# Cross attention: the spreading of queries and keys issued behind the scores of the second head pair

### What does this kernel compute?

```python
qkv = x @ w_in.T + b_in
q, k, v = jnp.split(qkv, 3, axis=-1)          # reshaped to (n, t, H=8, d=8), t = 256
scores = jnp.einsum('bqhd,bkhd->bhqk', q, k) / jnp.sqrt(d)
scores = jnp.where(band[None, None], scores, neg)   # |query - key| <= 64
attn = jax.nn.softmax(scores, axis=-1)
o = jnp.einsum('bhqk,bkhd->bqhd', attn, v).reshape(n, t, e)
```

### Which lines change?

On TensorE the matmuls of the spreading are issued behind the second call of the scores, where they stood in front of it. On ScalarE the activation of the spreading is issued behind the exponentials of heads 0 and 1, where it stood in front of them. No instruction is added or removed.

```diff
@@ TensorE, one step of the pipeline
                     stage(turn_o, s - NORMALISE)
                     stage(turn_max, s - MAX)
                     stage(values, s - VALUES)
+                    scores(wait, base, s - SCORES, 2, live)
                     stage(spread, s - SPREAD)
-                    scores(wait, base, s - SCORES, 2, live)
                     stage(project, s - PROJECT)
                     stage(turn_back, s - BACK)
                     stage(project_out, s - OUT)
@@ ScalarE, one step of the pipeline
-            steps(act, [(exps, SCORES_T + 1, 2), (exps, SCORES_T + 1, 3), (spread, SPREAD), (exps, SCORES_T, 0), (exps, SCORES_T, 1),
+            steps(act, [(exps, SCORES_T + 1, 2), (exps, SCORES_T + 1, 3), (exps, SCORES_T, 0), (exps, SCORES_T, 1), (spread, SPREAD),
                         (project, PROJECT), (turn_back, BACK), (project_out, OUT), (mixed, MIX)])
```

### What did one profiled run look like?

How to read it: one execution, slowest core, us unless ns; L and a number is a source line. 1 busy time by engine, 2 the same in 40 slices (tenths; PEclk the granted TensorE clock), 3 DMA queues, 4 the chain that set the end, 5 groups by cost and what they waited for, 6 DMA issues and landing times. The chain is left out here.

```text
span 2301.2 us, 51371 instructions
## 1 busy us (share of the span) xinstructions
PE 2036.2 (88%) x17193; PEld 1634.9 (71%) x17344; DVE 1612.9 (70%) x4765; ACT 1126.2 (49%) x2882; POOL 1068.0 (46%) x1644
## 2 busy tenths in 40 slices
PE   6788888888895888888888849999999999999998
PEld 4576676667674555555555538888888888888887
DVE  2779889988985777777777645756565656565644
ACT  2576676666672666767666614322222222222222
POOL 0565655556562566666666626623222322222222
PEclk9899999999997899999999959999999999999999
DMA  6000001010001001000010012200000000000000
GB/s 184 23 2 20 29 29 38 11 39 29 11 29 51 16 28 33 30 27 27 30 34 27 23 62 78 74 19 10 19 11 19 10 19 11 19 10 19 1 19 10
DMA packets 54509, 68.04 MB, mean 30 GB/s; under 512 B 5120, under 2 KB 48512, under 8 KB 54112
## 3 DMA queue, kind: packets, MB, share of 16 engines
q1 hardware_dynamic: 52272, 61.01, 8.7%
q0 software_dynamic: 1536, 4.20, 0.5%
q10 hardware_dynamic: 528, 0.52, 0.1%
HBM read 48.94 MB, written 16.78 MB: 29 GB/s over the span
## 5 line engine op out<-in xcount | busy, mean ns | idle before, releaser
L377 POOL TENSOR_TENSOR g_lo<-g,g_hi 128x512 fp32r<-128x512 f32 x200 | 262.8, 1314 | 605.7 <-ACT g_hi L347 605.7
L1545 POOL TENSOR_SCALAR_AFFINE_SELECT probs<-probs 128x254 f32<-128x254 f32 (+1 forms) x1024 | 324.7, 353 | 225.4 <-ACT probs L1505 223.2
L1611 DVE CUSTOM_DVE_ANT_0 banded<-s_q,band_sb 128x192 f32<-128x192 f32 x1024 | 304.8, 354 | 116.6 <-PE s_q L1391 116.5
L498 DVE SCALAR_TENSOR_TENSOR g<-g,h_ps 128x512 f32<-128x512 f32 x200 | 137.3, 687 | 346.7 <-ACT g L351 343.4
L280 PE MATMUL h_ps<-xt_hi,w_hi 128*128 128x512 f32 x800 | 347.9, 435 | 4.2 <-DVE g L504 2.7
L347 ACT ACTIVATE g_hi<-g 128x512 fp32r<-128x512 f32 x200 | 126.4, 632 | 390.6 <-DVE g L504 355.1
L280 PE MATMUL h_ps<-xt_hi,w_lo 128*128 128x512 f32 x800 | 316.9, 396 | 0.0
L280 PE MATMUL h_ps<-xt_lo,w_hi 128*128 128x512 f32 x800 | 316.4, 395 | 0.0
L1505 ACT ACTIVATE probs<-s_k 128x384 f32<-128x384 f32 x512 | 223.0, 488 | 66.8 <-PE s_k L1396 58.0
L1043 ACT ACTIVATE prob<-s_ps,shift 128x64 f32<-128x64 f32 x512 | 152.5, 324 | 205.6 <-DVE shift L1137 205.6
L304 PE MATMUL y_ps<-w_hi,g_lo 128*128 128x256 f32 x800 | 228.8, 286 | 0.0
(11 more groups left out here) (204 smaller groups left out, 5145.3 us busy)
## 6 DMA issues: line engine op xcount, KB each, us to landing
x_res<-x SPq DMA_DIRECT2D x16, 512.0 KB, 3.9
x_in<-x SPq DMA_DIRECT2D x15, 512.0 KB, 4.4
x_res<-w_experts SPq DMA_DIRECT2D x13, 384.0 KB, 3.1
w_stage<-w_experts SPq DMA_DIRECT2D x12, 384.0 KB, 3.3
x<-x_sb SPq DMA_DIRECT2D x8, 512.0 KB, 2.9
xn<-xn_sb SPq DMA_DIRECT2D x8, 512.0 KB, 2.9
res<-x SPq DMA_DIRECT2D x32, 128.0 KB, 2.0
enc<-ctx_in SPq DMA_DIRECT2D x32, 128.0 KB, 2.2
```

The costliest lines, as they stand in the source:

```text
L377: pool.tensor_tensor(g_lo[u % 2][:], g[u % 2][:], g_hi[u % 2][:].bitcast(F32), ALU.subtract).then_inc(S["g_lo_ready"], 1)
L498: dve.scalar_tensor_tensor(gs, gs, 1.0, h1_ps[s % 2][:], ALU.add, ALU.mult).then_inc(S["silu_ready"], 1)
L1545: last = pool.affine_select(part, part, [[0, 2], [step, count]], ALU.is_ge, zero, base=least, channel_multiplier=-step)
L1611: last = dve.tensor_tensor_reduce(banded[h % 2][:, c], s_ps[h % 2][:, c], mask_in[:, c], scale=1.0, scalar=MASKED, op0=ALU.add, op1=ALU.ma ...
```

### What were the times without the change?

| | us |
|---|---|
| median of 3 runs | 2302.93 |
| lowest, highest | 2302.66, 2307.09 |
| the profiled execution's own time | 2302.83 |
| its span | 2301.2 |
| PE, DVE busy over the span | 2036.2, 1612.9 |
| ACT, POOL busy over the span | 1126.2, 1068.0 |
| 800 to 1300 us (500 us of cross attention): PE, DVE, ACT, POOL busy | 436.96, 386.84, 349.08, 317.96 |

### What did the forecast say?

It took a TensorE-VectorE loop in the cross attention to set the pace; the second half's growth, taken as 68 us from 58 to 79, added to 2302.9 gave 2371 us, range 2338 to 2395 us.

### Did it help?

New time over old: 1.0353, so slower.

The changed kernel takes 2383.6 us (median of 4 runs, 2380.58 to 2386.73) against 2302.8 us for the kernel before: a ratio of 1.0353, 95% interval 1.0325 to 1.0381. That is 81 us more.

The account below looks back on a forecast made before the run.

Parts of the forecast that it names:

- taking the spreading out of the first half: Cross attention, before the second scores: TensorE idles 0.79 us there for the shifted queries, so the half shortens by little.
- the second half would grow: Cross attention, second scores to next first scores: 73 to 93 us of matmuls less 14.5 us idle, 58 to 79 us.
- the 0.57 to 0.73 us for the four matmuls: Spreading on TensorE, per unit: 0.73 us from first start to last end, 0.57 us if their pipeline overlaps what follows.
- the way to the other side: TensorE starts second scores earlier and fits spreading into lost time; 0.1 us a unit gained gives 2290 us; faster: chance 0.04.
- a second bound of the same half: ScalarE's exponentials, then the activation making `qk`: 2.12 us against 1.90 us, at least 0.22 us a unit, 28 us in all.

### Why the time grew, and where the prediction was right and wrong

The main cause of the 81 us is twofold, and both parts were isolated. In each step of the cross attention TensorE works in two halves: from the scores of the first head pair to those of the second, where it waits for VectorE, and from there to the next first pair, where it has hardly any slack. The change took four matmuls from the half with slack to the half without. That lengthens the second half by some 0.35 us in the mean of 128 steps, about 45 us: with four such matmuls added behind the second scores and nothing moved, the stage grew from 569.6 to 613.1 us, with TensorE's clock at 1.00 between 800 and 1300 us as before. And after the change the clock fell to a mean of 0.92 in that stretch, with parts of it at 1.2 instead of 2.4 GHz: about 35 us. With the four matmuls issued in both places the clock was 1.00 again and the stage took 614.9 us against 650.0 us after the change; with them left out altogether it was 0.79, and the kernel took 2384 us, beside 2309 us for the kernel before on the same chip, although it had less to do. A sum over the halves in the changed kernel's own trace comes out near this: some 41 us at full clock, and some 40 us in halves that the low clock touched.

The prediction, point by point:

- It said that taking the spreading out of the first half shortens that half by little, as VectorE's shifted queries end it. Right: at full clock the median first half stayed at 2.42 to 2.47 us (2.43 before), and the idle time ended by the shifted queries rose from 49 to 111 us instead. But it took this added idle time to be free, and it wasn't (the last point of this list).
- It said that the second half would grow by the matmuls' own length less its idle time, 58 to 79 us over the kernel. The mechanism was right, the size too large: the stage grew by 43.5 us when four such matmuls alone were added there. The term that was mis-sized is the 0.57 to 0.73 us for the four matmuls. They do hold the engine for 0.57 to 0.58 us, but in a half that is issued without a gap the groups behind them follow more closely, so that a half with an output projection grew by 0.39 us, one with the projection of queries and keys by 0.47 us, and one with a transposition, which had 0.34 us of slack, by 0.14 us. So a part of the way to the other side that it named, spreading that fits into time the second half loses between its groups, did happen: 0.18 us of 0.57 with an output projection.
- It named a second bound of the same half, ScalarE's: exponentials and then the activation, at least 2.12 us, or 28 us in all. The bound is there, but not quite so high: with ScalarE's order alone changed, the halves of 1.90 to 1.98 us became 2.08 to 2.14 us, as the two activations overlap by 0.12 us, and halves with the projection of queries and keys, which took 2.25 us anyway, grew by 0.02 us: 19 us in all. In the changed kernel TensorE's own work is longer in most halves, and the two didn't add up, as it said.
- It assumed full clock throughout. This step is missing from it and is worth 35 us, nearly half of the loss. That the forecast of 2371 us came within 13 us of 2383.6 is luck: a term that was some 23 us too large stood in place of one of 35 us that wasn't there.

The idle times with which the clock fell are short. No wait of TensorE's matmuls in 400 us of the stage was longer than 1.4 us, as the first waits of the changed kernel between 850 and 1250 us show (total us, times, longest us):

```profile
PE s_q L1391 <- DVE q L1617: 70.2, 79, 1.4
PE m_ps L1429 <- ACT o_t L1509: 2.6, 9, 0.3
```

The kernel before, at full clock, waited there in half of the steps only, and 0.8 us at the longest:

```profile
PE s_q L1391 <- DVE q L1617: 35.2, 45, 0.8
```

The Trainium skill, "TensorE: Matmul & The Clock Gate", section "A second HAM failure mode: psum-queue depth-cycling", tells of a kernel in which short idle times between groups of matmuls, not one long gap, made the clock swing between its two levels. This trace agrees, with its longest wait of 1.4 us.

Left open: why the clock also fell, to a mean of 0.95, when only ScalarE's order was changed and the first half was as full as before. There 32 us of new idle time stood in the second half. Of the 45 us that the stage grew by in that kernel, 19 us are the longer second halves at full clock, some 8 us the first halves in which the maxima start late, and the remaining 18 us stand in halves at the low clock. Open, too, is how far ScalarE's order has a share in the fall of the clock in the changed kernel, as TensorE's part of the change wasn't run alone. And the idle time in front of the scores doesn't tell by itself how far the clock falls: it was 114 us in the changed kernel at a clock of 0.92, and 109 us without the four matmuls at 0.79.

### What carries over to other kernels?

Before moving work on an engine that waits twice in a loop, read which of its waits has slack: work in the half where it waits for another engine was free here, and cost 0.35 us a step in the half where it didn't wait. Count TensorE's idle time as something that can have a price of its own: where a change makes a stretch emptier, look at the granted clock after it, and if it has fallen, test the price with a repeat of matmuls in the idle time.

### What did the runs show of the hardware?

In this loop TensorE lost its full clock with no wait longer than 1.4 us between 850 and 1250 us. Leaving out 508 matmuls in waiting time took the granted clock between 800 and 1300 us from 1.00 to 0.79 and the kernel from 2309 to 2384 us; issuing the four matmuls of each step twice in the changed kernel took the clock from 0.92 to 1.00 and the time from 2384 to 2351 us.
